# A recurrent scan with a transformer tail behind it: transpositions as products with the identity, an addend as a number, fillers counted in halves

**Trace summary.** One profiled execution on the slowest core, in us unless ns is written; L12 is line 12 of the kernel. 1 busy time (PEld: TensorE's weight loads), 2 busy tenths in 40 slices (PEclk: granted clock), 3 DMA queues, 4 the chain that ended last, 5 costly groups with the idle time before them and its releaser, 6 DMA issues. The chain is left out here.

```text
span 1212.1 us, 18697 instructions; the slowest of 8 cores (1206.4 to 1212.1 us)
## 1 busy us (share of the span) xinstructions
PE 1069.8 (88%) x6394; PEld 600.0 (50%) x6394; DVE 527.6 (44%) x1739; ACT 540.5 (45%) x2253; POOL 232.1 (19%) x705
## 2 busy tenths in 40 slices
PE   2668759979877999999999999999999999998764
PEld 1234522222233455555666665666666666655543
DVE  2654558558547211112444343444434334435444
ACT  1335124715722244444655554555545555533321
POOL 2121251112114000000121111222212122214240
PEclk9889889979987899999999999999999999999986
DMA  6830330020000100000000000000000000000000
GB/s 138 174 92 2 87 84 11 2 70 3 2 1 1 52 1 1 1 1 1 2 1 2 1 1 1 1 2 1 2 1 2 1 1 1 2 1 1 1 1 8
DMA packets 20335, 22.88 MB, mean 19 GB/s; under 512 B 4677, under 2 KB 15800, under 8 KB 19784
## 3 DMA queue, kind: packets, MB, share of 16 engines
q1 hardware_dynamic: 19920, 21.51, 7.0%
q10 hardware_dynamic: 312, 0.10, 0.0%
HBM read 16.50 MB, written 1.70 MB: 15 GB/s over the span
## 5 line engine op out<-in xcount | busy, mean ns | idle before, releaser
L1908 PE MATMUL ps<-busy,ident_bf 128*128 128x512 bf16 x1454 | 402.2, 378 | 0.0
L2106 ACT ACTIVATE rnn_act<-ps 64x1 f32<-64x1 f32 x1024 | 167.3, 163 | 288.4 <-PE ps L2013 272.1
L2323 DVE SCALAR_TENSOR_TENSOR rnn_history<-rnn_act,tail_sign 128x1 f32<-128x1 f32 x512 | 112.5, 220 | 421.2 <-ACT rnn_act L2108 421.1
L2013 PEld LDWEIGHTS ps<-rnn_history,early_rnn_wh 128*64 128x64 f32 x1024 | 97.8, 134 | 202.8 <-DVE rnn_history L2323 175.1
L2014 PE MATMUL ps<-rnn_history,early_rnn_wh 128*128 128x1 f32 x1024 | 195.9, 261 | 0.0
L1908 PEld LDWEIGHTS ps<-busy,ident_bf 128*128 128x128 bf16 x1454 | 151.9, 120 | 61.2
L2014 PEld LDWEIGHTS ps<-rnn_history,early_rnn_wh 128*128 128x128 f32 x1024 | 152.3, 188 | 7.6
L2013 PE MATMUL ps<-rnn_history,early_rnn_wh 128*64 128x1 f32 x1024 | 141.4, 207 | 0.9 <-DVE rnn_history L2323 0.9
L2108 ACT ACTIVATE rnn_act<-ps 128x1 f32<-128x1 f32 x512 | 87.6, 171 | 12.3
L593 PE MATMUL ps<-l_KS,l_QS 128*128 128x512 bf16 (+1 forms) x192 | 71.1, 376 | 11.8 <-DMA l_QS<-l0a_mparts 7.9
L584 PE MATMUL ps<-busy,ident_bf 128*128 128x512 bf16 x96 | 39.2, 464 | 20.5 <-PEq L162 15.4
(11 more groups left out here) (504 smaller groups left out, 1456.7 us busy)
## 6 DMA issues: line engine op xcount, KB each, us to landing
tail_w_in<-in_L_attn_W_in SPq DMA_DIRECT2D x1, 1552.0 KB, 10.5
l_QS<-l_parts SPq DMA_DIRECT2D x6, 256.0 KB, 5.2
l_KS<-l_parts SPq DMA_DIRECT2D x6, 256.0 KB, 5.8
w_routed<-in_moe_wT SPq DMA_DIRECT2D x1, 1024.0 KB, 14.1
early_moe_up<-in_moe_gate_upT SPq DMA_DIRECT2D x1, 1024.0 KB, 5.3
l_ex_w_in<-in_L_ffn_w_in SPq DMA_DIRECT2D x1, 768.0 KB, 8.1
l_ex_w_out<-in_moe_w_outT SPq DMA_DIRECT2D x1, 768.0 KB, 12.4
l_QS<-scratch_qk SPq DMA_DIRECT2D x3, 256.0 KB, 4.1
```

The lines of the kernel that those rows point to most:

```text
L1908: pe.matmul(idle_ps, core.ident_bf[:], core.busy[:], start=True, stop=True)
L2013: pe.matmul(gates[:, k:k + 1], wh[:, 1, 0:RNN_H], history[:, k:k + 1], start=False, stop=True, skip_group_check=True).then_inc(gate_summed, 1)
L2106: a.activation(act[hf * RNN_H:(hf + 1) * RNN_H, k % 2, 1:2], gates[:, k:k + 1], ACT.Tanh).then_inc(bent_s, 1)
L2323: v.scalar_tensor_tensor(out=history[:, k + 1:k + 2], in0=act[:, k % 2, 1:2], scalar=w.sign[:], in1=act[:, k % 2, 0:1], op0=ALU.add, op1=A ...
```

**Old kernel.**

| | us |
|---|---|
| timed executions | 1213.4, 1254.21, 1265.28 |
| profiled execution, its own time | 1213.93 |
| span of its slowest core (core 7) | 1212.1 |
| spans of the 8 cores | 1206.4 to 1212.1 |
| PE busy / ACT busy / DVE busy | 1069.8 / 540.5 / 527.6 |
| fillers of the scan and its tail (L1908) | 402.2, 1454 of them |
| VectorE's operation of the recurrence (L2323) | 112.5, 512 of them, 220 ns each |
| VectorE idle before it, until ScalarE was done | 421.1 |
| mean granted TensorE clock, cores 0 to 7 | 0.950 to 0.954 |

**Reference program.**

```python
# layer 2, attention slot: 512 steps, one after the other
def step(h, xt):
    cat = jnp.concatenate([xt, h], axis=-1)
    ff1 = jnp.tanh(cat @ ff1_w.T + ff1_b)
    ff2 = jnp.tanh(cat @ ff2_w.T + ff2_b)
    t_i = jax.nn.sigmoid((cat @ ta_w.T + ta_b) * TIME_DELTA + (cat @ tb_w.T + tb_b))
    h_new = ff1 * (1.0 - t_i) + t_i * ff2
    return (h_new, h_new)
h_last, cfc_seq = jax.lax.scan(step, h0, jnp.swapaxes(ssm_out, 0, 1))
layer_out = x + cfc_out @ out_w.T + out_b
...
# layer 2, feed-forward slot
h = _bitlinear(x, w_fc) + gate * (x @ v.T @ fast_b.T @ u.T)
r = jnp.maximum(h, 0.0)
return _bitlinear(r * r, w_proj)
...
# layer 3, attention slot: four layers h = h + mamba2(rmsnorm(h)), in each
conv = cb + sum((xp[:, k:k + L, :] * cw[:, k] for k in range(D_CONV)))
xBC = jax.nn.silu(conv)
hs = hs * dA_t[:, :, None, None] + dtx_t[..., None] * B_t[:, None, None, :]
y = _rmsnorm(y * jax.nn.silu(z), gw)
```

**Patch.** The four transpositions of the tail ("bit_turn", "turn", the three of "turn_x0") become products with the fp32 identity. The addend of VectorE's operation becomes the number 1.0; ScalarE takes the tanh of the lower half with scale -1, and the preparations multiply by 0.5 instead of a tile of +-0.5, so the sign tile and its load go. The fillers are counted in halves: up to five halves (2.5 products) behind a step where it was up to three products, with new tables of columns and durations, 1135 ns in place of 1190 for a plain step, and no fillers asked for behind "turn_x0" and two instead of three behind "turn".

```diff
-        own(g.tensor_scalar(self.half[:], w.sign[:], 0.5, None, ALU.mult))
-        own.mark(g.tensor_scalar(w.rnn_out[:], w.rnn_out[:], self.half[:], None, ALU.mult))
+        own.mark(g.tensor_scalar(w.rnn_out[:], w.rnn_out[:], 0.5, None, ALU.mult))
...
-KEEPERS = {"mix": 2, "bit_turn": 2, "bit_up0": 1, "bit_up1": 1, "bit_down0": 1, "bit_down1": 1, "turn": 3, "project0": 1,
-           "project1": 1, "project_z": 0, "turn_x0": 2, "turn_x1": 0, "sums": 2, "decay0": 1, "decay1": 1, "decay2": 1,
+KEEPERS = {"mix": 2, "bit_turn": 2, "bit_up0": 1, "bit_up1": 1, "bit_down0": 1, "bit_down1": 1, "turn": 2, "project0": 1,
+           "project1": 1, "project_z": 0, "turn_x0": 0, "turn_x1": 0, "sums": 2, "decay0": 1, "decay1": 1, "decay2": 1,
            "decay3": 1, "decay4": 1, "inside0": 2, "inside1": 2, "state": 0, "inside2": 1, "inside3": 2, "turn_y": 1, "out": 0}
 END_STEPS = ("end_square", "end_add", "pause", "end_norm")
 
...
 
 
 TAIL_CYCLES = {"mix": 512, "bit_up0": 1024, "bit_up1": 1024, "bit_down0": 1024, "bit_down1": 1024, "project0": 1024, "project1": 1024,
-               "project_z": 1056, "turn_x1": 1536, "sums": 64, "decay0": 1024, "decay1": 1024, "decay2": 1024, "decay3": 1024,
+               "project_z": 1056, "turn": 512, "bit_turn": 512, "turn_x0": 1536, "turn_x1": 1536, "sums": 64, "decay0": 1024, "decay1": 1024, "decay2": 1024, "decay3": 1024,
                "decay4": 1024, "inside0": 256, "inside1": 256, "state": 1536, "inside2": 256, "inside3": 256, "turn_y": 512, "out": 1536}
-TAIL_NS = {"mix": 300, "bit_turn": 150, "bit_up0": 520, "bit_up1": 520, "bit_down0": 520, "bit_down1": 520, "turn": 150, "project0": 520,
-           "project1": 520, "project_z": 600, "turn_x0": 370, "turn_x1": 730, "sums": 440, "decay0": 520, "decay1": 520, "decay2": 520,
+TAIL_NS = {"mix": 300, "bit_turn": 270, "bit_up0": 520, "bit_up1": 520, "bit_down0": 520, "bit_down1": 520, "turn": 270, "project0": 520,
+           "project1": 520, "project_z": 600, "turn_x0": 800, "turn_x1": 730, "sums": 440, "decay0": 520, "decay1": 520, "decay2": 520,
            "decay3": 520, "decay4": 520, "inside0": 440, "inside1": 440, "state": 630, "inside2": 550, "inside3": 440, "turn_y": 350, "out": 730}
 LEAST_SHARE = 0.47
 
 
+STEP_NS = 1135
+
+
 def keepers_behind():
+
 
     counts, cycles, took = [], [], []
     for k in range(SEQ):
         steps = steps_behind(k)
-        n = min([KEEPERS.get(step[2], 3) for step in steps] + [3])
+        n = min([2 * KEEPERS.get(step[2], 3) for step in steps] + [5])
         tail = sum(TAIL_CYCLES.get(step[2], 0) for step in steps)
         own = 550 + sum(TAIL_NS.get(step[2], 0) for step in steps)
+        pace = STEP_NS
         while True:
-            ns = max(1190, own + 216 * n)
-            if k < 2 or sum(cycles[-2:]) + tail + n * BANK >= LEAST_SHARE * 2.4 * (sum(took[-2:]) + ns):
+            ns = max(pace, own + 108 * n)
+            if k < 2 or sum(cycles[-2:]) + tail + n * BANK // 2 >= LEAST_SHARE * 2.4 * (sum(took[-2:]) + ns):
                 break
             n += 1
         counts.append(n)
-        cycles.append(tail + n * BANK)
+        cycles.append(tail + n * BANK // 2)
         took.append(ns)
     return counts
...
-                        pe.transpose(turn_ps, core.X[:, t, :], core.ident[:]).then_inc(sem["bit_turned"], 1)
+                        pe.matmul(turn_ps, core.X[:, t, :], core.ident[:], start=True, stop=True).then_inc(sem["bit_turned"], 1)
...
-                        pe.transpose(turn_ps, xn[:], core.ident[:]).then_inc(sem["turned"], 1)
+                        pe.matmul(turn_ps, xn[:], core.ident[:], start=True, stop=True).then_inc(sem["turned"], 1)
...
-                            pe.transpose(x_turn_ps[:, j * P:(j + 1) * P], xs[:, j, :], core.ident[:])
+                            pe.matmul(x_turn_ps[:, j * P:(j + 1) * P], xs[:, j, :], core.ident[:], start=True, stop=True)
...
-                    keep_clock(KEEPERS_BEHIND[k])
+                    keep_clock(KEEPERS_BEHIND[k] // 2)
+                    if KEEPERS_BEHIND[k] % 2:
+                        pe.matmul(idle_ps[:, 0:BANK // 2], core.ident_bf[:], core.busy[:, 0:BANK // 2], start=True, stop=True)
...
-                        a.activation(act[hf * RNN_H:(hf + 1) * RNN_H, k % 2, 1:2], gates[:, k:k + 1], ACT.Tanh).then_inc(bent_s, 1)
+                        a.activation(act[hf * RNN_H:(hf + 1) * RNN_H, k % 2, 1:2], gates[:, k:k + 1], ACT.Tanh, scale=(-1.0, 1.0)[hf]).then_inc(bent_s, 1)
...
-                    v.scalar_tensor_tensor(out=history[:, k + 1:k + 2], in0=act[:, k % 2, 1:2], scalar=w.sign[:], in1=act[:, k % 2, 0:1], op0=ALU.add, op1=ALU.mult).then_inc(stepped, 1)
+                    v.scalar_tensor_tensor(out=history[:, k + 1:k + 2], in0=act[:, k % 2, 1:2], scalar=1.0, in1=act[:, k % 2, 0:1], op0=ALU.add, op1=ALU.mult).then_inc(stepped, 1)
```

More of the change, by code:

```diff
@@ L1604, in __init__ @@
         self.rnn_bias = sb("rnn_out_bias", [P, D])
-        self.sign = sb("sign", [P, 1])
         self.loaded = nc.alloc_semaphore(name="tail_loaded")
@@ L1618, in load @@
         sp.dma_start(self.rnn_bias[:], d["L2_attn_out_b"].rearrange("(a n) -> a n", a=1).broadcast_to([P, D])).then_inc(self.loaded, 16)
-        sp.dma_start(self.sign[:], d["sign"]).then_inc(self.loaded, 16)
-    LOADS = 10
+    LOADS = 9
 class TailWork:
@@ L1635, in __init__ @@
         self.fv = s.sb("fv", [BIT_R, P])
-        self.half = s.sb("half", [P, 1])
-        self.half_v = s.sb("half_v", [P, 1])
         self.ternary, self.chain_s, self.exped = s.sem("ternary"), s.sem("ve_chain"), s.sem("exped")
@@ L1735, in add_low @@
         v.wait_ge(early.rnn_in, 48)
-        own(v.tensor_scalar(self.half_v[:], w.sign[:], 0.5, None, ALU.mult))
         for x in (early.rnn_wx, early.rnn_wh, early.rnn_b):
@@ L1739, in add_low @@
             own(v.scalar_tensor_tensor(out=x[:, 1, :], in0=x[:, 2, :], scalar=0.5, in1=x[:, 1, :], op0=ALU.mult, op1=ALU.add))
-        own(v.tensor_scalar(early.rnn_wh[:, 0:2, :], early.rnn_wh[:, 0:2, :], self.half_v[:], None, ALU.mult))
+        own(v.tensor_scalar(early.rnn_wh[:, 0:2, :], early.rnn_wh[:, 0:2, :], 0.5, None, ALU.mult))
 BIT_STEPS = ("mix", "pause", "mix_norm", "bit_turn", "bit_up0", "bit_up1", "bit_relu", "bit_square",
@@ L2773 @@
     arrays["rnn_out"] = _np.concatenate([i["L2_attn_out_w"].T] * 2)
-    arrays["sign"] = _np.concatenate([-_np.ones((64, 1), f), _np.ones((64, 1), f)])
     arrays["bit_fastT"] = i["L2_ffn_fast_b"].T
```

**After the run.** Change in run time: +8.1%.

The changed kernel takes 1345.82 us in the median of four executions (1327.19 to 1560.0), the kernel before 1240.66 (1213.4 to 1265.28). Some executions of each kernel run in a slower state, and the ratio of 1.0805 (95% interval 1.0403 to 1.1207) compares the faster ones alone: 1327.19 us and a fifth execution of 1309.86 us against 1213.4 and 1227.12 us. So the change is slower by 8%, where 1194 us and a gain were forecast.

What follows compares the result with a forecast made beforehand. Plain steps were bounded by both TensorE's own work and the round trip through ScalarE and VectorE. Gains of 4.7, 12, 1.6 and about 1 us made 19 off 1213.9: 1194 us, range 1180 to 1212.

Steps and rivals of the forecast that it cites:

- The way to the other side: Tile 0: fewer columns per plain step halve the granted clock, kernel ends near 1260 us; 0.12 for over 2% slower.
- The shorter round trip: Recurrence steps: round trip falls 0.053 us to about 1.135; plain step gains 0.037 us on average, tile 0 4.7 us.
- The steps behind the later tiles: Scan steps behind tiles after tile 0: each layer gains 1.0 us, 12 us for twelve layers.
- The step of the three transpositions: Behind later tiles: products add about 0.43 us and three fillers go, a change of -0.22 us.
- The gain at the sums: Step of the sums behind later tiles: loses one of its five fillers, a change of -0.22 us.
- The sum: Whole kernel: 4.7 us in tile 0, 12 for layers, 1.6 between them, about 1 in the last tile; 19 us off.

**Why the prediction was wrong.**

**The main cause.** The forecast held that the granted clock would most likely stay at 1.00 through the scan, and put 0.12 on anything over 2% slower. That is the step that failed. The fillers, cut from three to two and a half behind most plain steps, no longer carry TensorE over one hold-up: a ScalarE table load of 1.28 us in the scan, behind which TensorE is idle for 1.07 us. Four to six us behind the load the clock fell to 0.50 on four of eight cores, for up to 307 us, in which work went at 0.56 of its pace: 135 us on the slowest core. Two single edits show it. With the load moved ahead of the scan the traced execution kept 1.00 on all cores through the scan and ended at 1184 to 1197 us by core (two of the other three, without a trace, took 1216.57 and 1269.84 us); with eight half fillers put into that idle the kernel took 1202.06 us in the median, 0.9852 of the kernel before. And thin fillers are needed for it: with six halves in place of five behind a plain step, all else as changed, the kernel took 1208.65 us and the clock held over an idle of 0.89 us, while the kernel before with nothing but the count in halves took 1298.86 us in the median, 1246.48 at best, and in its trace the clock fell on all eight cores.

**The way to the other side was named, in the wrong place.** The forecast saw a falling clock in tile 0 (the first 128 steps, which hold nothing but recurrence and fillers), and priced it at 1260 us. Tile 0 kept 1.00 throughout (410 to 560 us on core 4). Thinness alone did not bring the clock down there; thinness with an idle did, some 20 steps into the next tile. An idle is not needed everywhere: with eight half fillers put into it, the clock still fell four times on three cores, without an idle of TensorE, each time 4.2 us behind the first product of a step of three transpositions, which has no fillers now; once for 44 us and three times for about 3 us. The trace of the kernel before showed the first spot: a table load at 585.77 us and 0.95 us of idle behind it, the weak point that three whole fillers still covered. The forecast's rows are from a layer at 740 to 770 us, and none is from the first one, where the load stands.

**The shorter round trip: right in direction, too small in size.** The round trip is TensorE's products, ScalarE's tanh, VectorE's new state and back. The addend as a number was to take VectorE's operation from 220 to 167 ns and a plain step from 1.19 to 1.135 us where fillers allow, 0.037 us on average. The operation takes 160 ns, and plain steps of tile 0 on a core that kept its clock take 1.10, 1.11 and 1.19 us in turn (timeline of core 3, kernel after):

```profile
500.38 0.28 PE L2012 MATMUL ps<-rnn_history,early_rnn_wh 128*64 128x1 f32 x2
...
501.49 0.28 PE L2012 MATMUL ps<-rnn_history,early_rnn_wh 128*64 128x1 f32 x2
...
501.94 0.81 PE L1907 MATMUL ps<-busy,ident_bf 128*128 128x512 bf16 x3
502.68 0.28 PE L2012 MATMUL ps<-rnn_history,early_rnn_wh 128*64 128x1 f32 x2
...
503.78 0.28 PE L2012 MATMUL ps<-rnn_history,early_rnn_wh 128*64 128x1 f32 x2
```

Each third step has six halves and stays at 1.19, as forecast, so the average gain is about 0.055 us, and tile 0 gained about 7 us where 4.7 were counted. What was mis-sized is the round trip before, taken to be as long as the step: with only the fillers counted in halves and the sign tile kept, a five-half step took 1.16 us (501.65 to 502.81), so the old 1.19 was TensorE's own list, and the round trip had been shorter than it.

**The steps behind the later tiles: right where the forecast looked.** The step of the three transpositions was to go from 1.56 to 1.34 us, that of the sums from 2.06 to 1.85. On core 3, which kept its clock, they take 1.29 (749.60 to 750.89) and 1.85 us (752.17 to 754.02):

```profile
749.60 0.28 PE L2012 MATMUL ps<-rnn_history,early_rnn_wh 128*64 128x1 f32 x2
...
750.05 0.91 PE L1958 MATMUL ps<-ident,rnn_xs 128*128 128x128 f32 x6
750.89 0.28 PE L2012 MATMUL ps<-rnn_history,early_rnn_wh 128*64 128x1 f32 x2
...
752.17 0.28 PE L2012 MATMUL ps<-rnn_history,early_rnn_wh 128*64 128x1 f32 x2
...
753.07 1.02 PE L1907 MATMUL ps<-busy,ident_bf 128*128 128x512 bf16 x4
754.02 0.28 PE L2012 MATMUL ps<-rnn_history,early_rnn_wh 128*64 128x1 f32 x2
```

The gain at the sums was counted for all twelve layers, but the kernel before had five fillers there in six of them and three in the other six, where the step grew from 1.64 to 1.85 us (core 7 before, core 3 after). A gain that was not counted made up for it: in those six layers the step of "decay1" went from 1.50 to 1.29 us.

**The sum.** It gave 19 us off: 18.3 in the scan and about 1 in the last tile behind it. The four cores that kept their clock end at 1188.2 to 1191.3 us, where cores of the kernel before ended at 1206.4 to 1212.1, about 20 us off. That the two numbers meet is partly luck. From VectorE's first operation on the state to its last, core 3 takes 643.3 us (408.4 to 1051.7) and core 7 of the kernel before 666.3 (408.8 to 1075.1), so the scan gained 23.0 us; what follows it takes 136.9 us against 137.0, so the last tile gained nothing; and on the four cores the scan began at 409.2 us on average, on the eight of the kernel before at 405.7. The time was set by the cores that lost their clock.

**Open.** Why four of eight cores in one execution fell and four did not, with the same idle; why the low clock lasted 41 to 307 us although TensorE was hardly ever idle in it; why it fell without an idle behind steps of transpositions when the big idle was filled; and what made the 1216.57 and 1269.84 us of two executions with the load moved.

**What to carry to other kernels.**

A filler count tuned to an average share has its margin spent where the engine waits, so before fillers are thinned, look in the trace for the longest single idle of TensorE in the stretch, and remove it or fill it. A table load inside a serial loop can make such an idle (1.07 us here); a warm-up with the right function ahead of the loop moves it (Exp in place of Tanh here, and no load was left in the scan). Then look for steps that have no fillers at all: with the idle filled, one of them was still followed by a fall that cost about 20 us. On eight cores one lost clock sets the time, so a gain of 20 us on each core is worth nothing if any core can lose 135.

**What was not expected of the hardware.**

The fall is not a matter of the idle alone: the same load with 0.95 and 0.89 us of idle and whole fillers around it left the clock at 1.00, with 1.07 us and five halves it fell on four cores of eight, and with halves in the otherwise unchanged kernel, at 1.07 us on core 4, on eight of eight. Once down, the clock stayed at 0.50 for 41 to 307 us although core 4's TensorE was busy for 291.39 of 297 us by the records; no run shows what brought it back.
